# A graph layer's pairwise factor: two of four element-wise functions taken over two turns at once, and the engines' orders written per pair

### Which function is being tuned?

```python
def logmap(p1, p2):
    sub = mobius_add(-p1, p2)
    sn = _norm(sub)
    return 2.0 / (sc * lambda_x(p1)) * artanh(sc * sn) * sub / sn

local_t = logmap(h[:, None, :], h[None, :, :])
scores = h_t @ att_wl
scores = scores[:, None] + (h_t @ att_wr)[None, :] + att_b[0]
adj_att = jax.nn.sigmoid(scores) * adj
support_t = jnp.einsum('ij,ijd->id', adj_att, local_t)
```

### What does the change do?

The first logarithm and the inverse root run over both turns of a pair in one instruction of up to 2048 columns; the buffers of a pair lie side by side (isq_two names the same memory as isq). The root and the logarithm of the sum stay one instruction per turn. ScalarE's order per pair is now: both logarithms of the sums of pair p, first logarithm of pair p + 1, its two roots, its inverse root. The root now waits for the logarithm that stands just ahead of it, and the inverse root for the root just ahead of it. VectorE's order per pair is: both products, guard 2p + 5, both add_gaps of pair p + 1, guard 2p + 6. The small operations on the scores follow pair 0. A guard now waits explicitly for the add_gap that read its buffer four turns earlier.

```diff
--- before.py
+++ after.py
@@ -216,6 +216,7 @@
         gap = [area(4 * b * KW, 4 * KW) for b in range(NB)]
         isq = [area((16 + 4 * b) * KW, 4 * KW) for b in range(NB)]
         fac = [area((32 + 4 * b) * KW, 4 * KW) for b in range(2)]
+        isq_two = [area((16 + 8 * b) * KW, 8 * KW) for b in range(2)]
         augS = A[:, 0:16, :].rearrange("p t f -> p (t f)").bitcast(BF16)
         augM = A[:, 16:32, :].rearrange("p t f -> p (t f)").bitcast(BF16)
 
@@ -318,6 +319,12 @@
         def stored_before(n):
 
             return 16 * sum(1 if is_half(i) else 2 for i in range(n % 2, n, 2))
+
+        NPAIR = NFP // 2
+
+        def pair_part(p):
+
+            return isq_two[p % 2][:, 0:2 * CH + (CH if is_half(2 * p + 1) else 2 * CH)]
 
         def turn_part(buf, n):
 
@@ -1134,21 +1141,24 @@
             fn(S("y1"), S("y0"), ACT.Ln, bias=1.0)
             fn(S("y2"), S("y0"), ACT.Ln, scale=-1.0, bias=1.0)
 
-            def ln_square(n):
-
-                act.wait_ge(s["square_ready"], n + 1)
-                buf = turn_part(isq[n % NB], n)
-                nc.scalar.activation(buf, buf, ACT.Ln, bias=par[:, NEGQ:NEGQ + 1])\
+            def ln_square(p):
+
+                act.wait_ge(s["square_ready"], 2 * p + 2)
+                nc.scalar.activation(pair_part(p), pair_part(p), ACT.Ln, bias=par[:, NEGQ:NEGQ + 1])\
                     .then_inc(s["ln_square_ready"], 1)
 
-            def roots(n):
-
-                act.wait_ge(s["ln_square_ready"], n + 1)
+            def square_root(n):
+
+                act.wait_ge(s["ln_square_ready"], n // 2 + 1)
                 if n >= 2:
                     act.wait_ge(s["factor_ready"], n - 1)
-                buf = turn_part(isq[n % NB], n)
-                nc.scalar.activation(turn_part(root[n % 2], n), buf, ACT.Exp, scale=0.5).then_inc(s["root_ready"], 1)
-                nc.scalar.activation(buf, buf, ACT.Exp, scale=-0.5).then_inc(s["isq_ready"], 1)
+                nc.scalar.activation(turn_part(root[n % 2], n), turn_part(isq[n % NB], n), ACT.Exp, scale=0.5)\
+                    .then_inc(s["root_ready"], 1)
+
+            def inverse(p):
+
+                act.wait_ge(s["root_ready"], 2 * p + 2)
+                nc.scalar.activation(pair_part(p), pair_part(p), ACT.Exp, scale=-0.5).then_inc(s["isq_ready"], 1)
 
             def ln_sum(n):
 
@@ -1158,17 +1168,21 @@
                     .then_inc(s["artanh_ready"], 1)
 
             ln_square(0)
-            roots(0)
-            for n in range(NFP):
-                if n + 1 < NFP:
-                    ln_square(n + 1)
-                ln_sum(n)
-                if n == 6:
-                    act.wait_ge(s["scores_row"], 1)
-                    nc.scalar.copy(srow_sb[0:NT, :], PS[0:NT, 7, 0:P]).then_inc(s["scores_row"], 1)
-                    act.wait_ge(s["scores_row"], 2)
-                if n + 1 < NFP:
-                    roots(n + 1)
+            square_root(0)
+            square_root(1)
+            inverse(0)
+            for p in range(NPAIR):
+                ln_sum(2 * p)
+                ln_sum(2 * p + 1)
+                if p + 1 < NPAIR:
+                    ln_square(p + 1)
+                    square_root(2 * p + 2)
+                    if p == 2:
+                        act.wait_ge(s["scores_row"], 1)
+                        nc.scalar.copy(srow_sb[0:NT, :], PS[0:NT, 7, 0:P]).then_inc(s["scores_row"], 1)
+                        act.wait_ge(s["scores_row"], 2)
+                    square_root(2 * p + 3)
+                    inverse(p + 1)
 
             def sigmoids(n):
 
@@ -1762,6 +1776,8 @@
 
             def guard(n):
 
+                if n >= NB:
+                    dve.wait_ge(s["sum_ready"], n - NB + 1)
                 dve.wait_ge(s["dist_ready"], n + 1)
                 width = HF if is_half(n) else CH
                 V.tensor_scalar(turn_part(gap[n % NB], n).rearrange("p (j x) -> p j x", j=2),
@@ -1778,7 +1794,7 @@
             def product(n):
 
                 dve.wait_ge(s["artanh_ready"], n + 1)
-                dve.wait_ge(s["isq_ready"], n + 1)
+                dve.wait_ge(s["isq_ready"], n // 2 + 1)
                 if n >= 2:
                     dve.wait_ge(s[f"factor_stored{n % 2}"], stored_before(n))
                 V.scalar_tensor_tensor(out=turn_part(fac[n % 2], n), in0=turn_part(root[n % 2], n), scalar=ATANH2_MAX,
@@ -1790,19 +1806,25 @@
             tt(S("y0"), S("ss"), S("rs"), ALU.mult)
             ts(S("y0"), S("y0"), MAXNORM, ALU.min)
             dve.sem_inc(s["act_asked"], 2)
-            guard(1)
-            guard(2)
+            for n in range(1, 4):
+                guard(n)
             add_gap(0)
-            for n in range(NFP):
-                product(n)
-                if n + 1 < NFP:
-                    add_gap(n + 1)
-                if n + 3 < NFP:
-                    guard(n + 3)
-                if n + 3 == NFP:
+            add_gap(1)
+            guard(4)
+            for p in range(NPAIR):
+                product(2 * p)
+                product(2 * p + 1)
+                if p + 1 < NPAIR:
+                    if 2 * p + 5 < NFP:
+                        guard(2 * p + 5)
+                    add_gap(2 * p + 2)
+                    add_gap(2 * p + 3)
+                    if 2 * p + 6 < NFP:
+                        guard(2 * p + 6)
+                if p == 0:
+                    scores()
+                if p == NPAIR - 3:
                     V.tensor_copy(Trow1[:, :, D:D + 1], S("ub").unsqueeze(2)).then_inc(s["ones_in"], 1)
-                if n == 2:
-                    scores()
 
             dve.sem_inc(s["tile_weighed"], NSIG)
```

### Where does the old version spend its time?

One profiled execution on the slowest core, in us unless ns is written; L12 is line 12 of the kernel. 1 busy time (PEld: TensorE's weight loads), 2 busy tenths in 40 slices (PEclk: granted clock), 3 DMA queues, 4 the chain that ended last, 5 costly groups with the idle time before them and its releaser, 6 DMA issues.

```text
span 1537.7 us, 23727 instructions
## 1 busy us (share of the span) xinstructions
PE 1271.5 (83%) x9199; PEld 918.5 (60%) x9199; DVE 1194.3 (78%) x1935; ACT 972.8 (63%) x1493; POOL 135.1 (9%) x93
## 2 busy tenths in 40 slices
PE   6999999999996899748887886799999996006897
PEld 5777777777776444522222221799998885006786
DVE  5777777777774223778888888789999998889994
ACT  6888888888883122458999999655555553622004
POOL 1000000000000000004444444000000000000000
PEclk9999999999997899867899989799999998558899
DMA  5555555555541000032433346667667772100001
GB/s 167 157 160 169 160 158 166 159 165 164 161 133 48 1 1 1 1 123 96 140 133 129 133 146 203 214 209 211 209 215 216 224 224 94 59 0 1 1 1 56
DMA packets 150707, 192.62 MB, mean 125 GB/s; under 512 B 9725, under 2 KB 121253, under 8 KB 150181
## 3 DMA queue, kind: packets, MB, share of 16 engines
q1 hardware_dynamic: 150404, 190.58, 39.6%
q0 software_dynamic: 192, 0.54, 0.1%
HBM read 147.02 MB, written 44.07 MB: 124 GB/s over the span
## 4 chain that ended last, share of the span: by engine, by line
PE 52%; DVE 18%; ACT 11%; issue 10%; POOL 7%; DMA 1%; SPq 1%; DVEq 0%; POOLq 0%; ACTq 0%
PE PS L668 14%; PE PS L641 9%; PE PS L856 8%; POOL arena L560 7%; PE PS L871 7%; PE PS L694 6%; ACT arena L1181 5%; DVE arena L1819 4%; PE PS L836 4%; PE PS L625 2%; PE PS L706 1%; DVE arena L1460 1%; DVE arena L1279 1%; DVE scal L1279 1%; DVE adjT L1899 1%
## 5 line engine op out<-in xcount | busy, mean ns | idle before, releaser
L856 PE MATMUL PS<-T,arena 128*128 128x129 f32 x2048 | 259.2, 280 | 25.4 <-DVE arena L1827 25.4
L668 PE MATMUL PS<-A,arena 128*128 128x129 f32 x2048 | 261.9, 281 | 5.3 <-DVE arena L1460 5.2
L856 PEld LDWEIGHTS PS<-T,arena 128*128 128x128 f32 x2048 | 239.9, 192 | 38.6 <-DVE arena L1827 35.1
L1181 ACT ACTIVATE arena<-arena,scal 128x512 f32<-128x512 f32 x256 | 170.7, 715 | 142.6 <-DVE arena L1819 142.5
L668 PEld LDWEIGHTS PS<-A,arena 128*128 128x128 f32 x2048 | 240.4, 193 | 7.7 <-DVE arena L1460 6.0
L1460 DVE TENSOR_TENSOR arena<-arena,adjT 128x1024 f32<-128x1024 f32 x128 | 156.8, 1225 | 83.0 <-ACT arena L1008 82.6
L811 PE MATMUL PS<-T 128*128 128x512 f32 (+1 forms) x288 | 176.0, 697 | 53.7 <-DVE arena L1767 53.5
L641 PE MATMUL PS<-T 128*128 128x512 f16 x768 | 187.4, 380 | 0.0
L1450 DVE SCALAR_TENSOR_TENSOR arena<-arena,PS 128x1024 f32<-128x1024 f32 x128 | 156.2, 1221 | 21.3 <-PE PS L641 8.4
L1001 ACT ACTIVATE arena<-arena,scal 128x512 f32<-128x512 f32 x256 | 169.1, 710 | 0.0
L1008 ACT ACTIVATE arena<-arena,par 128x1024 f32<-128x1024 f32 x128 | 159.0, 1242 | 0.3 <-DVE arena L1450 0.3
(11 more groups left out here) (191 smaller groups left out, 1524.8 us busy)
## 6 DMA issues: line engine op xcount, KB each, us to landing
arena<-in_adj_dram SPq DMA_DIRECT2D x128, 512.0 KB, 3.7
A<-factor SPq DMA_DIRECT2D x128, 512.0 KB, 4.3
factor<-arena SPq DMA_DIRECT2D x136, 256.0 KB, 2.5
arena<-row_scalar SPq DMA_DIRECT2D x14, 256.0 KB, 4.7
A<-in_x_dram SPq DMA_DIRECT2D x4, 512.0 KB, 6.1
x_spill<-A SPq DMA_DIRECT2D x1, 2048.0 KB, 7.4
h_spill<-arena SPq DMA_DIRECT2D x4, 512.0 KB, 4.3
T<-h_spill SPq DMA_DIRECT2D x4, 512.0 KB, 4.6
```

What stands on the lines that cost most here:

```text
L668: last = nc.tensor.matmul(out_group(c, k), ring[n % NR][:, at:at + P], X1[:, J, :], start=(J == 0 and k in (0, KT - 1)), stop=(J == NT - 1 ...
L856: last = nc.tensor.matmul(out2(c)[:, k // 2, k % 2, :], wbuf[n % NW][:, at:at + P], Trow1[:, J, :], start=(J == 0 and k % 2 == 0), stop=(J ...
L1181: nc.scalar.activation(sig[n % NSIG][:, jj * CH:(jj + 1) * CH], srow[c % 2], ACT.Sigmoid, bias=S("sc_j")[:, J:J + 1]).then_inc(s["sig_read ...
```

### How fast was the old version?

| | us |
|---|---|
| time, median of 3 | 1537.31 (1536.97 to 1539.27) |
| profiled execution, its own time | 1539.77 |
| its span | 1537.7 |
| ScalarE busy in the span | 972.8 (63%) |
| VectorE busy | 1194.3 (78%) |
| TensorE matmuls busy | 1271.5 (83%) |
| factor stage, first logarithm's first start to the last product's start | 689.5 to 967.7 |

### Did it help?

Run time went down by 0.72%.

The changed kernel takes 1526.20 us (median of 4, 1525.09 to 1527.82) beside 1537.14 us before: ratio 0.9928, 95% interval 0.991 to 0.9945, some 11 us faster.

What follows compares the result with a forecast made beforehand. ScalarE was taken to set the factor stage's pace, 3.87 us a turn. Merging's 2.5 us plus 6 us of idle time made 8.5 us less than 1537.3: 1529 us predicted, range 1524 to 1535.

Steps and rivals of the forecast that it cites:

- The main cause: Factor stage: seven ScalarE logarithm waits for GpSimd's square, 6.6 us in all; guards five turns ahead should recover 6 us.
- Merging two instructions into one: ScalarE's first logarithms and inverse roots, merged per pair of turns: 0.05 to 0.08 us a pair, 2 to 3 us over 36.
- two instructions fewer: ScalarE, per pair: one logarithm and one inverse root fewer save 0.17 + 0.08 = 0.25 us.
- the two self-waits: ScalarE, per pair: first root directly behind its logarithm costs 0.12 us more, inverse root behind the second root 0.08.
- The second one: ScalarE's inverse root directly follows the second root it waits for: estimated cost 0.08 us a pair.
- step of the sum: One of two gains for the factor stage: 2.5 us from merged ScalarE instructions, 6 us from ScalarE's idle time.
- start and scores cancel: Stage start, with the fourth guard ahead of the first sum, and the scores should about cancel; no size given.
- The way to slower: VectorE, in order and released later, delays the second logarithm 0.4 us each pair: about 1545 us; chance of slower 0.08.

### Why was the prediction right, and what it got by compensation?

The forecast was 1529 us (1524 to 1535), 8.5 us less than before; the kernel takes 1526.2 us, 10.9 less.

**The main cause: ScalarE no longer waits for GpSimd's square behind the half-wide turns.** The forecast put 6 of its 8.5 us there. In the trace of before, ScalarE, which sets the stage's pace, idled seven times for about 1 us, 6.6 us in all, until a square came whose guard VectorE had run only three turns ahead. After, none of the seven is left. With the guards one turn earlier and nothing else changed, all seven waits vanished, the stage went from 278.2 to 272.4 us and the time from 1537.6 to 1530.5. So the earlier guards alone carry 5.7 us by the stage and 7.1 by the time. This step was right, and the waits themselves were worth a little more than their 6.6 us, since each also cost some overlap with the instruction ahead: a pair with a half-wide turn got 1.12 us shorter for an idle time of 1.01. That the stage gained only 5.7 us has a reason that the forecast did not see. The earlier guard moved a full-wide square on GpSimd onto the small score operations of VectorE, and one of them, with 128 x 32 values, then lasted 1.90 us, beside 1.04 before and 0.19 where no square runs; ScalarE's wait at that point grew from 2.6 to 4.0 us (0.9 of the 1.4 us are this operation, 0.5 a full-wide guard in the place of a half-wide one).

**Merging two instructions into one: nothing in the time, about 0.8 us in the pairs.** The forecast gave 2 to 3 us, 0.05 to 0.08 us for each of 36 pairs: 0.25 us saved by two instructions fewer, less about 0.12 and 0.08 us where an instruction now directly follows the one whose result it waits for. With the merging alone taken back, the kernel took 1527.86 us beside 1527.80, a pair 7.70 us beside 7.69. The saving was as forecast, 0.18 + 0.07 us; the two self-waits cost 0.13 + 0.11. The second one, estimated at 0.08 with no row to stand on, was the term too small. Over the pairs behind the first the merged kernel was 0.8 us ahead, and it lost 0.8 us in the first pair, where ScalarE waited longer for VectorE. The Trainium skill, page "ScalarE: Activation LUTs", section "What ACT_TABLE_LOAD costs", gives an ACTIVATE with a pointer bias as about 280 ns + 0.833 ns per column, one with immediates as 186 ns + 0.833, and an overlap of about 93 ns between neighbours. The traces agree: 1.13 us at 1024 columns and 1.99 at 2048 with the pointer bias, 1.04 at 1024 without, 0.09 overlap. An estimate by that page for two instructions fewer is 0.19 + 0.09 us a pair, beside the 0.18 + 0.07 measured. In these runs an instruction that waits for its immediate predecessor loses that overlap, and 0.02 to 0.04 us more.

**The order per pair, with its longer lead: unforecast, 2.6 us by the time and 4.1 by the stage.** Neither step of the sum had it. From the kernel with early guards alone to the one with early guards and pair order, still unmerged, the time fell from 1530.5 to 1527.9 us and the stage from 272.4 to 268.3. The traces show 3.0 us of that as ScalarE's waits for VectorE (6.6 to 3.6: at the scores 4.0 to 1.3, at the last half-wide turn 0.8 to none, at the start 0.5 more), and about 1 us as the shorter pair, 7.70 against 7.74 us over 28 full pairs: two logarithms in PSUM one behind the other take 1.84 us, 0.92 each, where one among the others took 0.94 to 0.95. Of the 2.7 us at the scores, 1.7 are the small VectorE operation, 1.90 us under GpSimd's square and 0.19 where the changed order puts it; so part of this gain only takes back what the earlier guards had lost. The forecast had start and scores cancel; against the kernel before they do (4.3 us of waits there, 4.5 after), but the last turn's 0.8 us was overlooked. These two kernels also differ in the guards' lead over the last product (four turns in the one, four and five in the other) and in the place of the score operations; no run took these and the order apart, so the gain belongs to them together.

Against the kernel before, the stage's 9.9 us divide so: 7.2 us are listed waits inside it (11.7 to 4.5), 6.6 of them the seven for GpSimd's square; a pair shorter by 0.05 us is about 1.8 us over 36 pairs; the last 0.9 us are not read one by one, and the overlap that the seven waits also cost is an estimated 0.5 to 0.8 of them (7 x 0.07 to 0.11).

So the time came out in the range by a large step that was right, a small one that was nought, and one of about the same size that was missed. That the last two made up for each other was luck.

**The way to slower did not come.** The fear was that VectorE, in its new order, would hold the second logarithm back by 0.4 us a pair. After, ScalarE's functions follow each other without a wait in the steady stretch, and VectorE idles 0.3 to 0.4 us at two points of a pair: its six operations fit. But there was little room beside it. With the guards of the changed kernel one turn less ahead the time was 1558.3 us, 30 us more, since the merged logarithm needs both squares, and waited for the second in 28 of the 36 pairs, 27.4 us in all. One more turn of lead for the guards is thus the main gain in the order per turn, and the order per pair needs its longer lead to gain at all.

### What carries over to other kernels?

Where the pacing engine shows a few equal waits for the same neighbour, look at what is irregular there (here, half-wide turns), and first try to let the producer run one turn further ahead if a buffer is free: that took one more semaphore wait and gave most of the gain. Then look at what the moved work now runs beside: here it landed on a small operation of another engine, and 0.9 us were lost again. Before merging small instructions, ask whether the merged one will stand directly between its producer and its consumer on the same in-order engine: each such self-wait gives back about the overhead that one instruction fewer saves. And if work is grouped by pairs, lengthen the lead of everything that feeds the pair with it.

### What did the runs show of the hardware?

- A ScalarE instruction that waits for the result of the one just ahead starts 0.02 to 0.04 us after that one's end; one that doesn't starts 0.05 to 0.1 us before it. The profile doesn't list this as a wait for another instruction; it is seen in the distances of the starts.
- An idle time of ScalarE at a wait for another engine cost 0.07 to 0.11 us more than the profile shows as idle (a pair of 8.58 us beside 7.69 with 0.82 us idle; 7.57 beside 6.45 with 1.01), as the overlap at its edge is lost too. With 28 such waits that was some 2 us.
- A VectorE operation that reads and writes SBUF only, started just behind a square on GpSimd (0.04 to 0.09 us behind its start), was held until that square had ended. The one with 128 x 32 values ended about 0.05 us after it and took 1.04 us beside a half-wide square and 1.90 beside a full-wide one, and 0.19 with none. One with 128 x 128 values, just ahead of the stage, took 1.98 us beside the first full-wide square in all six profiles, and the one before it, with the same shape, 0.34. Guards, sums and products of VectorE, which read PSUM, took their usual 1.22 to 1.23 us beside squares. The runs show the blocking, not what in the chip makes it.
